# 7x7 window attention: the centring product dropped, the residual centred ahead by a mean that goes through DRAM

### What does this kernel compute?

```
x + grid_block(window_block(group_norm(x)))       # x: 1 x 128 x 224 x 224, f32

tblock(x):                                        # once on 7x7 windows, once on 32x32 windows
    net = softmax(q k^T * sqrt(32) + bias) v @ proj_w.T + proj_b + x      # 4 heads of 32
    net = (net - mean) * rsqrt(var + eps) * g + b
    return net + (net @ fc1_w.T + fc1_b) @ fc2_w.T + fc2_b
```

### Which lines change?

The product with the centring matrix is gone. A strip's mean over channels is taken ahead by four products of 32 output rows each into one bank, copied out by ScalarE, written by SyncE to a row in DRAM, and read back to all 128 partitions into a buffer of its own, `means`, ahead of the next restacking of the strip's first half. GpSimd subtracts it from the normalised input to make the residual (in turn 0 of the strip, before it was turn 3 of the strip ahead); VectorE adds the projection's bias together with the residual. ScalarE squares `z` from SBUF at the head of its turn, and the variance's product stands where the centring product stood.

```
 SyncE, in turn i of strip s
+    if there(s + 1, NSTRIP) and i == 1:
+        sp.wait_ge(taken["mn"], s + 2)
+        if positive(s + 1):
+            sp.wait_ge(mean_in, 16 * (s + 1))
+        sp.dma_start(strip_row[0, :].rearrange("(a t) -> a t", a=P // SQUARE),
+                     mean_s[0:P:SQUARE, :]).then_inc(mean_out, 16)
+        sp.wait_ge(mean_out, 16 * (s + 2))
+        if positive(s + 1):
+            sp.wait_ge(res_made, s + 1)
+        sp.dma_start(means[:, :], bass.AP(strip_row.tensor, 0, [[0, P], [1, STRIP]])).then_inc(mean_in, 16)
     if there(s + 1, NSTRIP) and i % 2:      # the 16 transfers of the restacking
 TensorE
-        t.wait_ge(taken["pj"], u - 3)
-        enter("cz", u)
-        t.matmul(m_ps[:, bank["cz"], 0:UT], c["center"][:, :], z[:, b, :], ...
+        t.wait_ge(sq_made, u - 3)
+        enter("var", u)
+        t.matmul(m_ps[:, bank["var"], 0:UT], c["mean_w"][:, :], sq[:, :], ...
...
-        t.wait_ge(taken["cz"], u - 3)
-        enter("var", u)
-        t.matmul(m_ps[:, bank["var"], 0:UT], c["mean_w"][:, :], sq[:, :], ...
+    if i == 0 and there(s + 1, NSTRIP):
+        if there(u - 4, NU):
+            t.wait_ge(taken["var"], u - 3)
+        if positive(s + 1):
+            t.wait_ge(taken["mn"], s + 1)
+        for a in range(P // SQUARE):
+            mm = t.matmul(m_ps[SQUARE * a:SQUARE * (a + 1), bank["var"], 0:UT],
+                          c["mean_w"][:, 0:SQUARE], xn[:, 1 - p, a * UT:(a + 1) * UT], start=True, stop=True)
+        mm.then_inc(made["mn"], 1)
 ScalarE
+    a.activation(sq[:, :], z[:, b, :], ACT.Square).then_inc(sq_made, 1)       # first in the turn
...
-    a.activation(sq[:, :], m_ps[:, bank["cz"], 0:UT], ACT.Square).then_inc(taken["cz"], 1)
+    a.activation(lnv[:, :], m_ps[:, bank["var"], 0:UT], ACT.Ln, ...           # was after the high part of k
...
+    if i == 0 and there(s + 1, NSTRIP):
+        a.activation(mean_s[:, :], m_ps[:, bank["var"], 0:UT], ACT.Copy).then_inc(taken["mn"], 1)
 VectorE
-    v.tensor_tensor(z[:, 1 - b, :], m_ps[:, bank["pj"], 0:UT], res[:, pr, q * UT:(q + 1) * UT], ALU.add)
+    v.scalar_tensor_tensor(z[:, 1 - b, :], m_ps[:, bank["pj"], 0:UT], c["proj_b"]["b"][:, 0:1],
+                           res[:, pr, q * UT:(q + 1) * UT], ALU.add, ALU.add)
 GpSimd
-    if i == 3 and there(s + 1, NSTRIP):
-        g.tensor_scalar(res[:, 1 - p, :], xn[:, 1 - p, 0:STRIP], c["proj_b"]["b"][:, 0:1], None, ALU.add)
+    if i == 0 and there(s, NSTRIP):
+        g.wait_ge(mean_in, 16 * (s + 1))
+        g.tensor_tensor(res[:, p, :], xn[:, p, 0:STRIP], means[:, :], ALU.subtract).then_inc(res_made, 1)
```

More of the change, by code:

```diff
@@ L107 @@
 KT_RUN = 2
-BLOCK_TURNS = [("v", 0, UPS, 0), ("o", 0, -3, 1), ("cz", 0, -4, 2), ("t", 0, -2, 0), ("t", 1, -2, 3),
-               ("k", 0, UPS, 1), ("var", 0, -4, 2), ("pj", 0, -3, 0), ("q", 0, UPS, 3), ("y", 0, -4, 2)]
+BLOCK_TURNS = [("v", 0, UPS, 0), ("o", 0, -3, 1), ("var", 0, -4, 2), ("t", 0, -2, 0), ("t", 1, -2, 3),
+               ("k", 0, UPS, 1), ("pj", 0, -3, 0), ("q", 0, UPS, 3), ("y", 0, -4, 2)]
 GRID_PER = {kind: 1 if kind == "mn" else 2 for kind in KINDS}
@@ L131, in tenant_before, with build @@
             return None
-def build(nc, x, w, out, net1, net2, inverses, token_rows):
+def build(nc, x, w, out, net1, net2, inverses, token_rows, strip_row):
     x_flat = x.rearrange("a c h w -> (a c) (h w)")
@@ L162, in build @@
         with ExitStack() as own:
-            block_stage(nc, own, x_flat, net_flat, kept)
+            block_stage(nc, own, x_flat, net_flat, strip_row, kept)
         with ExitStack() as own:
@@ L416, with block_stage @@
 RESTACK = 16 * NH * 4
-def block_stage(nc, own, x_flat, net_flat, c):
+def block_stage(nc, own, x_flat, net_flat, strip_row, c):
     def sb(name, shape, dt=F32):
@@ L445, in block_stage @@
     z = sb("z", [P, 2, UT])
+    mean_s = sb("mean_s", [P, UT])
+    means = sb("means", [P, STRIP])
     sq = sb("sq", [P, UT])
@@ L469, in block_stage @@
     taken = {k: sem(f"b_took_{k}") for k in KINDS}
-    lnv_made = sem("b_lnv_made")
+    sq_made = sem("b_sq_made")
+    mean_out, mean_in = sem("b_mean_out"), sem("b_mean_in")
     rstd_made = sem("b_rstd_made")
@@ L499, in body @@
                     half = i // 2
+                    if there(s + 1, NSTRIP) and i == 1:
[7 more added lines that the diff above has]
+                            sp.wait_ge(res_made, s + 1)
+                        sp.dma_start(means[:, :], bass.AP(strip_row.tensor, 0, [[0, P], [1, STRIP]])
+                                     ).then_inc(mean_in, 16)
                     if there(s + 1, NSTRIP) and i % 2:
@@ L578, in body @@
                     if there(u - 4, NU):
-                        t.wait_ge(taken["pj"], u - 3)
-                        enter("cz", u)
-                        t.matmul(m_ps[:, bank["cz"], 0:UT], c["center"][:, :], z[:, b, :],
-                                 start=True, stop=True).then_inc(made["cz"], 1)
+                        t.wait_ge(sq_made, u - 3)
+                        enter("var", u)
+                        t.matmul(m_ps[:, bank["var"], 0:UT], c["mean_w"][:, :], sq[:, :],
+                                 start=True, stop=True).then_inc(made["var"], 1)
                     if there(u - 2, NU):
@@ L598, in body @@
                                  start=True, stop=True).then_inc(made["k"], 1)
-                    if there(u - 4, NU):
-                        t.wait_ge(taken["cz"], u - 3)
-                        enter("var", u)
-                        t.matmul(m_ps[:, bank["var"], 0:UT], c["mean_w"][:, :], sq[:, :],
-                                 start=True, stop=True).then_inc(made["var"], 1)
+                    if i == 0 and there(s + 1, NSTRIP):
[5 more added lines that the diff above has]
+                            mm = t.matmul(m_ps[SQUARE * a:SQUARE * (a + 1), bank["var"], 0:UT],
+                                          c["mean_w"][:, 0:SQUARE], xn[:, 1 - p, a * UT:(a + 1) * UT],
+                                          start=True, stop=True)
+                        mm.then_inc(made["mn"], 1)
                     if there(u - 3, NU):
@@ L614, in body @@
                         enter("y", u)
+                        if i == 0 and there(s + 1, NSTRIP):
+                            t.wait_ge(taken["mn"], s + 2)
                         t.matmul(m_ps[:, bank["y"], 0:UT], mlp_t[:, :], z[:, b, :],
@@ L634, in body @@
                     b = i % 2
+                    if there(u - 4, NU):
+                        a.wait_ge(taken["pj"], u - 3)
+                        if positive(u - 4):
+                            a.wait_ge(made["var"], u - 4)
+                        a.activation(sq[:, :], z[:, b, :], ACT.Square).then_inc(sq_made, 1)
                     if there(s + 1, NSTRIP):
@@ L646, in body @@
                     if there(u - 4, NU):
-                        a.wait_ge(made["cz"], u - 3)
-                        if positive(u - 4):
-                            a.wait_ge(made["var"], u - 4)
-                        a.activation(sq[:, :], m_ps[:, bank["cz"], 0:UT], ACT.Square).then_inc(taken["cz"], 1)
+                        a.wait_ge(made["var"], u - 3)
+                        a.activation(lnv[:, :], m_ps[:, bank["var"], 0:UT], ACT.Ln,
+                                     bias=c["eps"][:, 0:1]).then_inc(taken["var"], 1)
                     if there(u - 2, NU):
@@ L659, in body @@
                         high("k", 2, s, i, u)
[L660 to L663, removed]
+                    if i == 0 and there(s + 1, NSTRIP):
+                        a.wait_ge(made["mn"], s + 2)
+                        if positive(s + 1):
+                            a.wait_ge(mean_out, 16 * (s + 1))
+                        a.activation(mean_s[:, :], m_ps[:, bank["var"], 0:UT], ACT.Copy).then_inc(taken["mn"], 1)
                     if there(u, NU):
@@ L733, in body @@
                             v.wait_ge(res_made, s + 1)
-                        v.tensor_tensor(z[:, 1 - b, :], m_ps[:, bank["pj"], 0:UT],
-                                        res[:, pr, q * UT:(q + 1) * UT], ALU.add).then_inc(taken["pj"], 1)
+                        v.nop(nofuse=True)
+                        v.scalar_tensor_tensor(z[:, 1 - b, :], m_ps[:, bank["pj"], 0:UT], c["proj_b"]["b"][:, 0:1],
+                                               res[:, pr, q * UT:(q + 1) * UT], ALU.add, ALU.add
+                                               ).then_inc(taken["pj"], 1)
                     if i == 2 and there(s + 2, NSTRIP):
@@ L771, in body @@
                                         ALU.subtract).then_inc(shift_done, 1)
-                    if i == 3 and there(s + 1, NSTRIP):
[L774 to L779, removed]
+                    if i == 0 and there(s, NSTRIP):
+                        g.wait_ge(mean_in, 16 * (s + 1))
+                        if positive(s - 1):
+                            g.wait_ge(taken["pj"], (s - 1) * UPS)
```

(4 more changed lines are left out.)

### What did one profiled run look like?

The page is one execution under the profiler, slowest core; times in us unless marked ns, Lnnn a source line. Parts: engine busy times, 40 slices in busy tenths (PEclk is TensorE's granted clock), DMA queues, the critical chain, the costliest instruction groups (busy, mean ns, idle before and its releaser), DMA issues. The chain is left out here.

```text
span 4900.0 us, 123136 instructions
## 1 busy us (share of the span) xinstructions
PE 4579.5 (93%) x46974; PEld 3128.3 (64%) x46974; DVE 4062.9 (83%) x6656; ACT 3805.9 (78%) x6727; POOL 1293.5 (26%) x968
## 2 busy tenths in 40 slices
PE   2899999997999999999999999999999999999943
PEld 1577777774666666666666666666666666666623
DVE  5688888884888888888888888888888888888833
ACT  0577777774888888888888888888888888888844
POOL 0455555552122122112212221121222112122100
PEclk7899999997999999999999999999999999999976
DMA  7566666662232222223222222222222222222168
GB/s 232 135 161 161 162 161 161 161 156 60 62 75 66 63 74 73 61 65 75 67 64 72 73 62 64 75 68 62 72 73 62 64 75 68 64 71 73 51 283 360
DMA packets 501738, 500.08 MB, mean 102 GB/s; under 512 B 283613, under 2 KB 402473, under 8 KB 498473
## 3 DMA queue, kind: packets, MB, share of 16 engines
q1 hardware_dynamic: 483752, 438.19, 33.7%
q10 hardware_dynamic: 16400, 28.38, 1.6%
q0 software_dynamic: 1008, 25.69, 1.2%
HBM read 208.21 MB, written 78.27 MB: 58 GB/s over the span
## 5 line engine op out<-in xcount | busy, mean ns | idle before, releaser
L1184 DVE CUSTOM_DVE_ANT_0 g_score<-g_s_ps,gbias 128x1024 f32<-128x1024 f32 x1568 | 1910.6, 1219 | 444.2 <-ACT g_probs L1138 228.7
L1138 ACT ACTIVATE g_probs<-g_score,row_min 128x1024 f32<-128x1024 f32 x1568 | 1802.7, 1150 | 464.2 <-DVE row_min L1184 456.9
L1033 PE MATMUL g_t_ps<-ident,g_probs 128*128 128x128 f32 x12544 | 1705.5, 275 | 21.2 <-DVE g_probs_t L1194 20.3
L1033 PEld LDWEIGHTS g_t_ps<-ident,g_probs 128*128 128x128 f32 x12544 | 1454.6, 141 | 419.3 <-DVE g_probs_t L1194 47.6
L1194 DVE COPY g_probs_t<-g_t_ps 128x512 f32<-128x512 f32 x1568 | 1075.6, 686 | 2.8 <-PE g_t_ps L1033 2.8
L1129 ACT ACTIVATE g_probs_t<-g_t_ps 128x512 f32<-128x512 f32 x1568 | 917.9, 585 | 97.8 <-PE g_t_ps L1033 92.5
L1049 PE MATMUL g_s_ps<-g_kstack,g_qstack 128*128 128x512 f16 x3136 | 942.6, 382 | 14.9 <-DMA g_qstack<-g_ql 14.3
L1077 PE MATMUL g_o_ps<-g_probs_t,g_vals 128*32 128x256 f32 x12544 | 839.0, 385 | 3.6 <-DVE g_probs_t L1194 0.4
L1049 PEld LDWEIGHTS g_s_ps<-g_kstack,g_qstack 128*128 128x128 f16 x3136 | 243.3, 98 | 456.4 <-issue 256.2
L1077 PEld LDWEIGHTS g_o_ps<-g_probs_t,g_vals 128*32 128x32 f32 x12544 | 335.2, 109 | 269.1 <-issue 138.3
L1247 POOL TENSOR_SCALAR fin<-g_y,out_b_g 128x512 f32<-128x512 f32 x98 | 153.3, 1565 | 1289.7 <-issue 1263.4
(11 more groups left out here) (149 smaller groups left out, 5549.4 us busy)
## 6 DMA issues: line engine op xcount, KB each, us to landing
stack<-parts SPq DMA_DIRECT2D x1024, 98.0 KB, 2.3
chunk<-in_x SPq DMA_DIRECT2D x49, 512.0 KB, 8.3
strip<-in_x SPq DMA_DIRECT2D x32, 784.0 KB, 8.1
net<-done_strip SPq DMA_DIRECT2D x32, 784.0 KB, 4.4
tokens<-net SPq DMA_DIRECT2D x196, 128.0 KB, 2.9
g_kstack<-g_kh SPq DMA_DIRECT2D x392, 64.0 KB, 2.0
g_kstack<-g_kl SPq DMA_DIRECT2D x392, 64.0 KB, 2.0
g_qstack<-g_qh SPq DMA_DIRECT2D x392, 64.0 KB, 2.0
```

What stands on the lines that cost most here:

```text
L1033: mm = t.transpose(t_ps[:, k, m * P:(m + 1) * P], probs[:, b, at:at + P], c["ident"][:, :])
L1138: a.activation(probs[:, b, :], score[:, b, :], ACT.Exp, bias=row_min[:, b:b + 1], scale=-1.0, accum_out=row_sum[:, p, s:s + 1]).then_inc(e ...
L1184: v_.tensor_tensor_reduce(score[:, b, :], s_ps[:, b, :], c["gbias"][:, h, at:at + GW, :].rearrange("p r c -> p (r c)"), 1.0, 3.0e38, ALU.a ...
```

### What were the times without the change?

| | |
|---|---|
| Time, median of three runs | 4901.29 us |
| Profiled execution, its own time | 4901.62 us |
| Its span | 4900.0 us |
| Busy share of the span: TensorE, VectorE, ScalarE, GpSimd | 93%, 83%, 78%, 26% |
| 500 to 700 us (block stage), busy: TensorE, VectorE, ScalarE, GpSimd | 199.27, 175.64, 154.81, 117.80 us |
| 500 to 700 us, DMA busy share | 0.63 |
| Scores' matmuls of the block stage, first and last start | 152.9 and 1111.3 us |
| Transfers into `stack`, 98.0 KB each, issue to landing, median | 2.3 us |
| Transfers of a strip in and out, 784.0 KB each, issue to landing, median | 8.1 and 4.4 us |
| Write of `inverses` in the global stage, 2.0 KB, issue to landing | 1.9 us |

### What was predicted before the run?

TensorE, full, and the restacking loop were taken to hold each strip at about 30.15 us. With the loop falling to about 29.5 us, 0.65 us off each of 32 strips gave 21 us: 4880 us, range 4848 to 4908.

### Did it help?

The kernel now needs 0.72% more time.

The changed kernel takes 4936.0 us, the median of five runs (4926.63 to 4942.7), against 4899.27 us before in the runs beside it: a ratio of 1.0072, with a 95% interval of 1.0056 to 1.0088. It is slower by about 35 us.

The account below looks back on a forecast made before the run.

Parts of the forecast that it names:

- the round trip: On SyncE ahead of the restacking: the mean's write and two issues of about 0.5 us need 3.0 us.
- the overrun: On SyncE: 3.0 us needed against 2.44 us idle; small and partly given back.
- the landing: In SyncE's queue: the mean's small write to DRAM lands in about 2 us.
- an earlier second restacking: In each strip: the second restacking starts earlier and gives back part of SyncE's small overrun; no separate size given.
- strongest way to the slower side: Mean's write lands in 4 to 5 us behind store and load, restacking over 2 us late per strip; about 4915 us.
- all slower outcomes together: Whole kernel: the chance given to a slower time was 0.20.
- the dropped product: On TensorE in the windowed attention: one product less per unit, 4 x 0.66 us per strip.
- a loop of its own: Windowed attention's restacking: 13.9 + 7.5 + 8.7 = 30.1 us per strip, falling only to about 29.5 us.
- by TensorE alone: Windowed attention, counting only TensorE's work: the strip would fall from 30.15 to about 28.2 us.
- The mean's four products: On TensorE, added once per strip: they run side by side, about 0.66 us in all.

### Why was the prediction wrong?

- **The main cause.** The mean's 6.1 KB write to DRAM was queued behind the strip's store and load of 784 KB each, and the queue's engine, SyncE, stood still until it had landed: 5.2 us per strip, where the prediction had about 2. That held back the restacking issued from the same queue, and the scores of the next strip with it. With the write issued ahead of the store and the load, and nothing else changed, the kernel took 4886.45 us, against 4936.0 with the change as it stands; SyncE's waits for the write fell from 134.2 to 3.5 us in all.
- **The failed step.** The prediction gave the round trip 3.0 us, "a small write that lands in about 2 us" and two issues, against 2.44 us in which SyncE was idle, and called the overrun small. The term that failed is the landing. The 2 us match a 2.0 KB write in the global stage (1.9 us), which stands behind no strip's store and load. Here the write stood behind 1.6 MB and took 5.2 us. From the end of the load's issue to the first moment at which a restacking could follow were 5.8 us (572.73 to 578.49, the end of the read's issue and 0.1 us for the next), an overrun of over 3 us, not 0.6. The prediction also expected part of it back from an earlier second restacking; in 16 of 31 strips SyncE was still the last to be ready. The prediction's strongest way to the slower side was this very mechanism, a write landing in 4 to 5 us, at about 4915 us, and all slower outcomes together had a fifth of the chances; the measured time lies 21 us above that.
- **What made it dearer.** From 200 to 1100 us TensorE's matmuls waited over 3 us for restacked operands in 9 strips, and the granted clock stood at 0.50 in 14 stretches, 65 us together (5.9 us of work after the wait that ended at 562.74). With filler products, whose results are overwritten, in that wait the clock stayed at 1.00 and the kernel took 4921.13 us, some 15 us less than the change. The prediction had no term for the clock; before the change it was 1.00 from 500 to 1080 us. The Trainium skill, "TensorE: Matmul & The Clock Gate", section "HAM oscillation — how this bites in real kernels", describes this: waits for DMA between bursts of matmuls throttle the engine again, and the next burst pays half rate. The trace agrees: 3.20 us idle, then 0.50, and the scores' matmuls took 1.07 in place of 0.70 us.
- **What was right, and where luck helped.** A unit, a quarter of a strip, did lose the 0.66 us of the dropped product (7.54 to 6.88). The prediction held that most of this would not reach the end, because the restacking forms a loop of its own (transfers out, scores, low parts, next transfers): it let the strip fall by 0.65 us, 21 us in all, where by TensorE alone it would fall from 30.15 to 28.2 us, 62 us in all. With the round trip left out the kernel took 4881.47 us against 4901.46, a gain of 20 us, and the matmuls' waits for restacked operands rose from 17.1 to 37.8 us: the direction and the loop were right. That 20 meets 21 so closely is in part luck. In the trace of that kernel the mean strip fell by 0.39 us (30.36 to 29.97), not 0.65, which makes 12.5 us over 32 strips, and its profiled execution was 14.7 us faster than the profiled one before (4886.93 and 4901.62); why the loop gave back less than was summed stays open. The mean's four products run side by side: 0.80 us from their start (570.35) to the next product's (571.15), against an assumed 0.66.
- **The account.** Dropping the product and taking the mean ahead is worth about 20 us; a round trip with its write ahead costs some 5 of them (4886.45 less 4881.47), which the spread of the runs does not clear; the write's place behind the strip's transfers costs about 50 more, of which about 15 or more come by way of the clock. Reading less back does not help while that wait stands: with 4 KB read in place of 784 KB the kernel took 4937.58 us.

How the other 35 us of these 50 split between the restacking's delay in one strip and the next wasn't taken apart.

### What carries over to other kernels?

A small transfer that an engine waits for should be issued ahead of large ones in the same queue, and its landing time is to be priced with what stands ahead of it, not from a place where nothing large does. Where a queue both waits and issues for the critical loop, a wait in it is a wait of that loop; look for its idle time in that queue's timeline, and set the whole round trip against it. When a forecast includes a new wait on TensorE of some microseconds, ask for the clock after it as well; here the lower clock took about 15 us or more of the 50.

### What did the runs show of the hardware?

- In one queue, a 6.1 KB write took 5.2 us from issue to the wait's end with a 784 KB store and a 784 KB load ahead, 3.85 us behind a load alone, 2.99 us behind a store alone, and no more than 1.7 us in nearly all strips ahead of both. The Trainium skill, "DMA: Bandwidth & Descriptors", section "Queues, rings and completion order", says that on each DMA engine descriptors are consumed in ring order; these four times agree with it.
- Yet 98 KB transfers issued 3 us and more after such a load landed in 2.4 us (median of those issued from 556 to 562 us before the change), though the load itself took 6.3 us. So a load ahead in the queue did not always delay what followed; what made the difference wasn't tried.
- Four products of 32 output rows each, 392 columns, took 0.80 us together, against 0.66 us for one of 128 rows.
- TensorE's granted clock stood at 0.50 when work began again after 3.20 us of idle time, and was back at 1.00 about 6 us later; with 0.56 us of idle time on the weight loads it stayed at 1.00. Between these, length alone did not tell: of two waits of 2.30 us in the changed kernel, the one that ended at 910.07 us was followed by 0.50, the one that ended at 785.12 us by 1.00.
